# Regrouping small TensorE products around the gathers of a fused attention and 4-bit MLP kernel

### Which function is being tuned?

```python
# x, ctx: (8, 128, 512); HID 512, INTER 1376, 4-bit weights, 8 to a word, groups of 128 rows
def dequant(qweight, scales, qzeros, g_idx):
    w = 4-bit values of qweight                       # K x N
    z = 4-bit values of qzeros + 1                    # groups x N
    return (w - z[g_idx]) * scales[g_idx]

def attention(key, value, query):
    sim = einsum('ncs,nds->ncd', key, query) * 128 ** -0.5
    return einsum('ncd,nds->ncs', softmax(sim, axis=1), value)

x = x + tanh(g_xattn[0]) * attention(ctx, ctx, layernorm(x))
f = layernorm(x)
h = silu(f @ Wgate) * (f @ Wup)                       # 512 -> 1376
x = x + tanh(g_ffn[0]) * (h @ Wdown)                  # 1376 -> 512
```

### What was edited?

`gather` takes a whole group of four and waits once, ahead of the group, for the latest reader of each kind; most groups, and `turn_zero_table`, `zeros_part` and `turn_hidden(0)`, change their places in TensorE's list. Four gather groups had been behind products 7, 9, 11 and 13 and are now behind 8, 10, 12 and 14; those behind 16 and 19 are now behind 17 and 20. The products of the zero points of chunks 0 and 1 now come together, right behind the gathers of product 12, and those of chunk 2 behind the gathers of product 20. The semaphores `projected` and `down_done` are raised by whichever product is now the last. VectorE copies the sums before it forms weight 9, and begins their split before it unpacks the words of chunk 2. The transpose of the down sums stands one product later, and the two products of the down zero points stand together.

```diff
+        GATHERS_BEHIND = (1, 4, 8, 10, 12, 14, 17, 20)
...
-            for n in range(8, 10):
-                weight(n)
+            weight(8)
             copy_sums()
+            weight(9)
+            sum_split(0)
             unpack(flat(words[2]), words_loaded[2])
-            sum_split(0)
...
-            def gather(n):
+            def gather(first, last):
...
-                if n >= RING:
-                    before = picked[n - RING]
-                    if is_late(before[0], before[2]):
-                        pe.wait_ge(scales_copied, late_of(*before) + 1)
+                replaced = picked[max(first - RING, 0):max(last - RING, 0)]
+                copied = [late_of(*job) + 1 for job in replaced if is_late(job[0], job[2])]
+                formed = [formed_of(*job) + 1 for job in replaced if not is_late(job[0], job[2])]
+                if copied:
+                    pe.wait_ge(scales_copied, max(copied))
+                if formed:
+                    pe.wait_ge(w_formed, max(formed))
+                for n in range(first, last):
...
             def turn_sums():
+                pe.wait_ge(x2_made, 1)
                 pe.wait_ge(sums_copied, 2)
-                pe.wait_ge(x2_made, 1)
...
                 project(j)
                 if j == 7:
                     turn_sums()
-                if j in (1, 4, 7, 9, 11, 13, 16, 19):
-                    first = {1: 4, 4: 8, 7: 12, 9: 16, 11: 20, 13: 24, 16: 28, 19: 32}[j]
-                    for n in range(first, min(first + RING, len(picked))):
-                        gather(n)
+                if j in GATHERS_BEHIND:
+                    first = RING * (GATHERS_BEHIND.index(j) + 1)
+                    gather(first, min(first + RING, len(picked)))
...
-                if j == 5:
+                if j == 4:
                     turn_zero_table()
                 if j == 12:
+                    for c in range(2):
+                        for gu in range(2):
+                            zeros_part(c, gu)
+                if j == 20:
                     for gu in range(2):
-                        zeros_part(0, gu)
-                if j in (15, 23):
-                    for gu in range(2):
-                        zeros_part(j // 8, gu)
-                if j == 21:
+                        zeros_part(2, gu)
                     turn_hidden(0)
...
-            project_down(FIRST_DOWN[1], (0,))
+            for i in range(FIRST_DOWN[1], FIRST_DOWN[1] + 2):
+                project_down(i, (0,))
             turn_down_sums()
-            for i in range(FIRST_DOWN[1] + 1, DT - 2):
+            for i in range(FIRST_DOWN[1] + 2, DT - 2):
                 project_down(i, (0,))
+            pe.wait_ge(down_sums_split, 3)
             zeros_part_down(1)
-            project_down(DT - 2, (0,))
-            project_down(DT - 1, (0,))
             zeros_part_down(0)
+            for i in range(DT - 2, DT):
+                project_down(i, (0,))
```

More of the change, by code:

```diff
@@ L667, in _ @@
         def _(pe):
-            def gather(n):
-                c, gu, t = picked[n]
-                if n == 0:
+            def gather(first, last):
+                if first == 0:
                     pe.wait_ge(pick_copied, 1)
                     pe.wait_ge(table_copied[1], 1)
-                if n == 2 * KT:
+                if first == 2 * KT:
                     pe.wait_ge(table_copied[0], 1)
-                if (c, t) == (3, DIRECT):
+                if picked[first][0] == 3 and picked[first - 1][0] != 3:
@@ L677, in gather @@
                     pe.wait_ge(table_copied[2], 1)
                     pe.wait_ge(pick_down_copied, 1)
-                if n >= RING:
-                    before = picked[n - RING]
-                    if is_late(before[0], before[2]):
-                        pe.wait_ge(scales_copied, late_of(*before) + 1)
-                    else:
[L684 to L692, removed]
+                replaced = picked[max(first - RING, 0):max(last - RING, 0)]
@@ new lines, in gather @@
+                copied = [late_of(*job) + 1 for job in replaced if is_late(job[0], job[2])]
[5 more added lines that the diff above has]
+                for n in range(first, last):
+                    c, gu, t = picked[n]
+                    if c == 3:
+                        rows = slice(ROWS * (t % KT), ROWS * (t % KT) + ROWS)
+                        pe.matmul(gather_bank(n), pick_down[rows, t // KT, :], table[rows, 2, :], start=True, stop=True,
+                                  tile_position=(rows.start, 0)).then_inc(gathered, 1)
+                    else:
+                        rows, slot = table_place(c, gu)
+                        pe.matmul(gather_bank(n)[:, 0:WIDTH[c]], pick_gu[rows, t, :], table[rows, slot, 0:WIDTH[c]],
+                                  start=True, stop=True, tile_position=(rows.start, 0)).then_inc(gathered, 1)
@@ L716, in project @@
                 else:
-                    pe.matmul(psum[:, acc_bank(c, gu), 0:WIDTH[c]], x2T[:, t, :], w_gu[c][:, gu, t, 0:WIDTH[c]], start=(t == 0), stop=False)
+                    mm = pe.matmul(psum[:, acc_bank(c, gu), 0:WIDTH[c]], x2T[:, t, :], w_gu[c][:, gu, t, 0:WIDTH[c]], start=(t == 0),
+                                   stop=(c > 0 and t == KT - 1))
+                    if c > 0 and t == KT - 1:
+                        mm.then_inc(projected, 1)
             def turn_sums():
+                pe.wait_ge(x2_made, 1)
                 pe.wait_ge(sums_copied, 2)
-                pe.wait_ge(x2_made, 1)
                 pe.transpose(sums_ps, sums[:, :], ident[:, :]).then_inc(sums_turned, 1)
@@ L730, in zeros_part @@
                 rows, slot = table_place(c, gu)
-                pe.matmul(psum[:, acc_bank(c, gu), 0:WIDTH[c]], high_half(sum_left[:, 2, :])[rows, :], zero_table[rows, slot, 0:WIDTH[c]],
-                          start=False, stop=True, tile_position=(rows.start, 0), skip_group_check=(c, gu) == (0, 0)).then_inc(projected, 1)
+                mm = pe.matmul(psum[:, acc_bank(c, gu), 0:WIDTH[c]], high_half(sum_left[:, 2, :])[rows, :], zero_table[rows, slot, 0:WIDTH[c]],
+                               start=False, stop=(c == 0), tile_position=(rows.start, 0), skip_group_check=(c, gu) == (0, 0))
+                if c == 0:
+                    mm.then_inc(projected, 1)
             def keep_busy(many):
@@ L762, in project_down @@
                     mm = pe.matmul(down_ps[half], hiddenT[:, i, :], w_down[:, i, columns], start=(i == 0), stop=(i == DT - 1), skip_group_check=True)
-                    if (i, half) == (DT - 1, 1):
-                        mm.then_inc(down_summed, 1)
+                    if i == DT - 1:
+                        mm.then_inc(down_summed if half == 1 else down_done, 1)
             def zeros_part_down(half):
-                pe.wait_ge(down_sums_split, 3)
-                pe.matmul(down_ps[half][:, 0:HALF], high_half(down_sum_left[:, 2, :]), zero_table[0:DOWN_SUM_ROWS, 1, half * HALF:(half + 1) * HALF],
-                          start=False, stop=True, skip_group_check=True).then_inc(down_done, 1)
+                mm = pe.matmul(down_ps[half][:, 0:HALF], high_half(down_sum_left[:, 2, :]), zero_table[0:DOWN_SUM_ROWS, 1, half * HALF:(half + 1) * HALF],
+                               start=False, stop=(half == 1), skip_group_check=True)
+                if half == 1:
+                    mm.then_inc(down_done, 1)
             def turn_zero_table():
@@ L832, in _ @@
             mm.then_inc(x2T_made, 1)
-            for n in range(4):
-                gather(n)
+            gather(0, RING)
             pe.matmul(x2_ps, probs[:, :], ctx_order[:, :], start=True, stop=True).then_inc(valued, 1)
```

### Where does the old version spend its time?

The page is one execution under the profiler, slowest core; times in us unless marked ns, Lnnn a source line. Parts: engine busy times, 40 slices in busy tenths (PEclk is TensorE's granted clock), DMA queues, the critical chain, the costliest instruction groups (busy, mean ns, idle before and its releaser), DMA issues.

```text
span 54.0 us, 990 instructions; the slowest of 8 cores (53.2 to 54.0 us)
## 1 busy us (share of the span) xinstructions
PE 48.7 (90%) x229; PEld 27.8 (51%) x229; DVE 33.7 (62%) x70; ACT 23.9 (44%) x47; POOL 26.4 (49%) x54
## 2 busy tenths in 40 slices
PE   0899978999999998999999999999999999999900
PEld 0676866674374645242225224255278888586500
DVE  1006498559989899986797969979507600151330
ACT  0900275746033782979989999501253040000000
POOL 3792518187795000047999999999930000000000
PEclk9999999999999999999999999999999999999999
DMA  0399799998200000000000000000000000000022
GB/s 0 74 297 184 199 311 288 310 337 255 109 0 12 0 0 0 0 0 12 0 0 0 0 0 0 0 0 0 0 12 0 0 0 0 0 0 0 0 97 97
DMA packets 1445, 3.50 MB, mean 65 GB/s; under 512 B 160, under 2 KB 672, under 8 KB 1312
## 3 DMA queue, kind: packets, MB, share of 16 engines
q1 hardware_dynamic: 1296, 3.31, 22.0%
q10 hardware_dynamic: 144, 0.13, 0.7%
HBM read 3.18 MB, written 0.26 MB: 64 GB/s over the span
## 4 chain that ended last, share of the span: by engine, by line
PE 87%; DVE 3%; issue 3%; ACT 2%; DVEq 0%; ACTq 0%
PE psum L717 33%; PE psum L762 18%; PE psum L737 6%; PE psum L712 5%; PE psum L691 4%; PE psum L744 3%; PE psum L830 2%; PE psum L815 2%; PE psum L835 2%; PE psum L687 2%; PE psum L796 2%; PE psum L731 2%; PE psum L788 1%; ACT x_c L625 1%; DVE ctxT L508 1%
## 5 line engine op out<-in xcount | busy, mean ns | idle before, releaser
L717 PE MATMUL psum<-w_gu,x2T 128*128 128x512 f32 (+1 forms) x40 | 19.2, 589 | 0.0
L762 PE MATMUL psum<-w_down,hiddenT 128*128 128x256 f32 (+1 forms) x44 | 10.5, 387 | 0.0
L717 PEld LDWEIGHTS psum<-w_gu,x2T 128*128 128x128 f32 x40 | 6.8, 189 | 6.0 <-issue 5.3
L350 POOL TENSOR_TENSOR w_gu<-late_words,w_gu 128x512 f32<-128x512 bf16 x8 | 9.8, 1266 | 0.0
L432 DVE SCALAR_TENSOR_TENSOR w_gu<-words,psum 128x352 f32<-128x352 uint8 (+1 forms) x16 | 8.8, 600 | 1.2 <-PE psum L691 1.0
L762 PEld LDWEIGHTS psum<-w_down,hiddenT 128*128 128x128 f32 x44 | 8.0, 189 | 1.3
L593 ACT ACTIVATE w_gu<-psum 128x512 f32<-128x512 f32 x8 | 4.3, 594 | 2.9 <-PE psum L691 2.7
L432 DVE SCALAR_TENSOR_TENSOR w_down<-down_words,psum 128x512 f32<-128x512 uint8 x7 | 4.4, 684 | 0.4 <-PE psum L687 0.4
L603 ACT ACTIVATE late_words<-words 128x512 bf16<-128x512 uint8 x8 | 4.6, 634 | 0.0
L737 PE MATMUL psum<-warm 128*128 128x256 bf16 x14 | 3.1, 418 | 1.6 <-DVE warm L499 1.6
L350 POOL TENSOR_TENSOR w_down<-late_words,w_down 128x512 f32<-128x512 bf16 x4 | 4.4, 1140 | 0.0
(11 more groups left out here) (109 smaller groups left out, 65.6 us busy)
## 6 DMA issues: line engine op xcount, KB each, us to landing
words<-words_in SPq DMA_DIRECT2D x2, 512.0 KB, 7.3
down_words<-down_in SPq DMA_DIRECT2D x1, 1024.0 KB, 10.6
words<-words_in SPq DMA_DIRECT2D x1, 352.0 KB, 5.3
ctx_order<-ctx_order_in SPq DMA_DIRECT2D x1, 256.0 KB, 3.4
x_order<-x_order_in SPq DMA_DIRECT2D x1, 256.0 KB, 3.3
tables<-tables_in SPq DMA_DIRECT2D x1, 132.0 KB, 3.9
out<-y SPq DMA_DIRECT2D x1, 128.0 KB, 1.9
out<-y ACTq DMA_DIRECT2D x1, 128.0 KB, 1.8
```

The source lines that it names most:

```text
L350: pool.tensor_tensor(tile, late_words[:, n, :], tile, ALU.mult).then_inc(late_formed, 1)
L717: pe.matmul(psum[:, acc_bank(c, gu), 0:WIDTH[c]], x2T[:, t, :], w_gu[c][:, gu, t, 0:WIDTH[c]], start=(t == 0), stop=False)
L762: mm = pe.matmul(down_ps[half], hiddenT[:, i, :], w_down[:, i, columns], start=(i == 0), stop=(i == DT - 1), skip_group_check=True)
```

### How long did it take before?

| | |
|---|---|
| three runs | 55.40, 55.47, 56.03 us; median 55.47 us |
| the profiled execution's own time | 55.51 us |
| its span from the first to the last instruction, slowest core | 54.0 us |
| spans of the 8 cores | 53.2 to 54.0 us |
| granted TensorE clock, mean of each core | 0.992 to 1.000 |
| busy PE (matmul), VectorE, GpSimd, ScalarE | 48.7, 33.7, 26.4, 23.9 us |
| chain that ended last, by engine | PE 87%, DVE 3%, issue 3%, ACT 2% |
| fp32 product of 128x512, each recorded as two matmuls | L717, 40 records |
| down products | L762, 44 records |

### Faster or slower?

Faster: a run takes 2.6% less time than it did.

The changed kernel takes 54.16 us (median of 4 runs, 54.01 to 54.25), the kernel before 55.44 us beside it; the ratio is 0.9739 with a 95% interval of 0.9699 to 0.9779, some 1.4 us. The slowest core's span is 52.6 us instead of 54.0 us, at a granted clock of 1.000 as before, and the 8 cores lie between 51.9 and 52.6 us.

The account below looks back on a forecast made before the run. TensorE was taken to bound the kernel where the change acts. The terms summed to 1.2 us, less 0.15 for new short waits, leaving about 1.05 us: 54.4 us predicted, range 53.8 to 55.2 us.

Parts of the forecast that it names:

- the turned sums: Waiting, transpose and gathers at the turn of the sums: 1.07 us would become 0.5 us, a gain of 0.5 us.
- Two cost as much as four, so most of a small group is not the columns: Small bf16 groups on TensorE: two zero-point products take 0.25 or 0.32 us, a full group of four gathers 0.33 us.
- Chunks 0 and 1: Their zero points directly behind gathers: some 0.55 us where 0.25, 0.33 and 0.32 stood, gaining 0.35 us.
- Chunk 2: Its zero points placed beside its gathers, a gain of about 0.1 us.
- The down part: Pairing the two 0.21 us zero-point products and moving the transpose by a product gives about 0.2 us.
- The zero table: Its transposes placed beside gathers, a gain of about 0.05 us.
- The way to slower: Later, jointly waiting gathers starve VectorE; third hidden chunk slips two microseconds: about 56.8 us; slower by over 2%: chance 0.05.

Follow-up runs that it names:

- the grouping alone: Kernel before with gate and up zero points grouped, chunks 0 and 1 behind product 12 away from gathers, gathers' places unchanged: 54.77 us, ratio 0.9858.
- the regrouping alone: Kernel before with zero points of chunks 0 and 1 behind product 13's gathers, chunk 2 behind 19's, zero-table transposes behind 4's: 55.56 us, ratio 1.0001.

### Why was the prediction right or wrong?

The total and its range were right (54.4 us said, 53.8 to 55.2; 54.16 us measured), the reason in general too: TensorE's list bounds the kernel, no work was removed, and what went is the cost of switching between fp32 products and small bf16 groups. But the terms were off in both directions, and it was luck that they cancelled; one of them, the turned sums, was wrong as a mechanism. Below, a passage is the way from fp32 products to a small group and back, and its tail is what the fp32 products behind the group take more.

**Main cause.** The change is faster because the small bf16 products stand in fewer groups between the fp32 products. With only the grouping of the gate and up zero points, put where nobody waits, the kernel took 54.77 us against 55.56 us (ratio 0.9858); with only the down part, whose zero points are paired and whose transpose stands a product later, 55.23 us against 55.55 us (0.9911). The two ratios multiply to 0.977, and the whole change measured 0.9739 (0.9699 to 0.9779).

**"Two cost as much as four, so most of a small group is not the columns": half right.** Two zero-point products took 0.32 us, four joined ones 0.33 us. But the four records, of 0.32 to 0.39 us each, all lie within 0.40 us: they run side by side in four bands of 32 rows. And a pair of 352 columns took 0.25 us, a pair of 512 columns 0.32 us, 0.44 ns for each column more. So some 0.22 us of a group of 512 columns is the time of one band's columns, an estimate from these two rows, and the rest some 0.1 us. Joining saves because the bands overlap and because a passage goes.

**Chunks 0 and 1, 0.35 us said.** The step that sized it looked only at the groups' own durations. A part of a passage's cost is in the fp32 products behind it: four records take 1.91 us behind a gather group and 1.72 us behind fp32 transposes, 0.19 us more. Joining two groups of zero points therefore saves the shorter group, some 0.25 us, and one such tail, 0.19 us, and 0.43 us was measured between products 12 and 16 with the grouping alone, without gathers near. In the whole change, where the joined group stands behind gathers, it costs 0.15 us instead of 0.33 us and has hardly a tail of its own: the four fp32 records behind it take 1.97 us instead of 1.91 us.

**Chunk 2, 0.1 us said.** The zero points fell from 0.32 to 0.21 us, as said, and the transposes behind them took 0.44 us instead of 0.59 us. Those of the first hidden chunk, now behind the bf16 group, rose from 0.33 to 0.48 us, which the shorter products behind them return: six records take 2.58 us there, 0.43 us each, where two stretches of four records had taken 1.91 and 1.72 us. The net is 1.91 + 0.33 + 1.72 + 0.32 + 0.59 = 4.87 us against 0.21 + 0.48 + 2.58 + 0.44 = 3.71 us for one product less (0.86 us), so 0.3 us.

**The turned sums, 0.5 us said: wrong as a mechanism.** The prediction took the 0.20 us wait and the 0.57 us gathers as time to be had by copying the sums 0.6 us earlier and placing an fp32 product between the transpose and the gathers. The sums can't be had that early: product 6 makes them, and in the whole change VectorE stood 0.43 us waiting for it and began the copies at 19.67 us instead of 19.86 us. With the earlier copies and the later gathers alone the kernel took 55.67 us (ratio 1.0025, interval 1.0004 to 1.0047). The gathers did shrink to 0.33 us, and the wait to 0.12 us. In return the product placed between transpose and gathers makes one passage more and took 1.03 us instead of 0.86 us, and at two places the two fp32 products behind a group grew from 1.91 to 2.03 us, because their weights, made by VectorE from later gathers, arrive just ahead of use: the weight load stands 0.68 us behind the one before it instead of 0.24 us. What VectorE's new order is good for shows beside the regrouping: with the grouping and the later gathers, but the old order, the stall at the sums is 0.29 us, in the whole change 0.02 us.

**The down part, 0.2 us said.** It gave 0.40 us on the chain, in the whole change and alone: the transpose went from 0.04 us of waiting and 0.27 us to 0.11 us (0.20 us), the zero points from 0.21 + 0.23 us to 0.32 us (0.12 us), and the products lost one tail (9.97 to 9.90 us, 0.07 us). The prediction had the places right and sized them too small, the transpose above all: it added 0.11 us where TensorE had no wait ahead of it, and 0.27 us where it had waited. Why isn't shown; the transpose of the first sums takes 0.30 us with a wait of 0.20 us and of 0.02 us alike.

**The zero table, 0.05 us said.** With its transposes beside gathers, product 7 ends 0.10 us sooner (6.67 us behind the first gate product's start instead of 6.77 us), as measured in the kernel with the regrouping alone. With VectorE's old order the stall at the sums took nearly all of it, 0.29 us instead of 0.20 us. In the whole change the stretch is 6.77 us as before: 0.08 us less around these transposes, 0.09 us more at the transposes of the down scales behind product 1 (0.31 instead of 0.22 us), whose cause stays open.

**The way to slower.** The prediction saw it in VectorE, whose third hidden chunk would come too late. That had 0.8 us to spare (ready at 41.13 us, turned from 41.95 us). The real danger was on ScalarE: with the zero points of chunk 0 behind product 13 instead of 12, the first tanh began 1.0 us later, four scale copies with it, and the gathers that needed their banks took 1.38 us instead of 0.33 us. The kernel was as slow as before (ratio 1.0001), its whole gain spent there.

The account of the chain, 1.48 us in all: 0.10 us are there at 6.05 us already, in the attention that the change leaves alone, and are a difference between two executions. Then 0.98 us between the end of product 7 and the end of the second turn of the hidden values: some 0.7 us go with the regrouping (19.84 to 19.16 us with the later gathers and without VectorE's new order) and 0.3 us with the rest, nearly all of it the stall (0.29 to 0.02 us). And 0.40 us in the down part. What the common wait adds, and VectorE's order alone in the kernel before, wasn't tried.

### What carries over to other kernels?

Where a stream of full fp32 products is broken by small products in another layout, count the passages, and within a group the columns of its longest band of rows, not the products: two products cost as much here as four, because the four lay in four bands and ran side by side. Part of the price stands in the records behind the group. Before a small product is moved next to its kind, look up who waits for its result and what stands behind that reader in its list: one product later, the zero points were cheap for TensorE and cost ScalarE, and then TensorE, a microsecond. A producer that feeds its consumer just in time shows no wait but longer records; look at when the weight loads start.

### What did the hardware show that I had not expected?

- Small products in different bands of 32 rows run side by side: four zero-point products, 0.32 to 0.39 us each, lie within 0.40 us.
- The tail behind a small group is not the same for all bf16 groups. Behind 32-row bf16 groups four fp32 records of 512 columns take 1.91 us instead of 1.72 us; behind the 60-row down zero points four of 256 columns take 1.07 us, where four undisturbed ones take 0.87 us (1.73 / 2). Behind the bf16 transposes of the zero table, which use all 128 rows, two records of 360 columns take 0.66 us in the kernel before, and 0.60 us undisturbed. "TensorEngine Tiling (Array Packing)" of the Trainium skill states in its section "Key Properties" that changing the tiling mode drains TensorE. The 0.19 us behind the 32-row groups are in line with it. No run here changed the rows with the type held, so which of the two sets the tail is not shown.
- With the regrouping alone, the gather group whose four banks came free one by one was stretched: 0.37 us for each of the last two gathers and 0.12 us of waiting ahead of each, where a group of four takes 0.33 us.
